# Sparse attention with a mixture of experts on one core: where the norm scale is applied, and which engine makes the rest of the up-weights

## The chip, the cores and the metric

One core of a Trainium2 chip runs the whole program. The metric is the device time in microseconds of one execution. The engines are PE (TensorE, matmuls), DVE (VectorE), ACT (ScalarE), POOL (GpSimd) and SP (SyncE, which issues DMAs); each runs its own list of instructions in order, and they wait for each other by semaphores.

## What is computed

The input is 4 sequences of 1024 rows of 128 values. The program is an attention part, a LayerNorm, an expert part and a second LayerNorm:

```python
scores = q @ k.T / sqrt(128)            # causal, per sequence
attn = softmax(only the 8 largest scores of a row)
x = layernorm(x + concat(local_msgs, attn @ v) @ Wo + bo)
xn = x * norm_scale * rsqrt(mean(x * x) + 1e-6)   # norm_scale: one value per column
r = xn @ w_router.T                     # 8 experts, the best 2 of each row
u, gate = split(xn @ w_up[e].T)         # w_up[e]: 512 x 128
y = (u * silu(gate)) @ w_down[e].T
x = layernorm(x + sum over the 2 experts of weight * y)
```

The norm scale is 128 values, one for each of the 128 columns of `xn`. The product with `w_up` sums over these columns, so the scale can be on the rows or on the weights.

## The kernel before

The 4096 rows are 32 tiles of 128. First come the local messages and q, k, v in chunks of 512 rows (to about 48 us). Then a loop over steps `u` does the attention of one tile per step: `top8`, `take8` and `probs` on DVE, `exps` on ACT, and on PE the scores, the transposes of the probabilities and the product with v. Every other sequence is walked backwards, so the width of a tile's scores goes up from 128 to 1024 and down again; it is widest around steps 23 and 24. Every four tiles are a group; some steps later the group is normed, routed to experts, and its rows are sent to buckets in DRAM (`send`, eight indirect DMAs by POOL, L1366). The step in which each part of this is done stands in the table `HOPS`. In steps 29 to 31 DVE also makes a table of the first 32 expert tiles (`table_first`, in small parts between the steps). SP reads it and fetches rows; then 71 beats follow, one tile of 128 rows of one expert in each: transpose (L539), store as `xgh` (ACT, L776) and `xgl` (DVE, L1158), up matmuls (L549 to L551), gate, down matmuls (L569), and a scatter of the result by POOL (L1379). The second norm ends the kernel.

The up product is made of rounded parts for accuracy. The weights `wup` are kept as a rounded part `wuph` (in the memory of the tile `spare`) and the rest `wupl` (it overwrites `wup`); the rows likewise as `xgh` and `xgl`. `up(j)` adds three products: `xgl` with `wuph`, `xgh` with `wupl`, `xgh` with `wuph`. In the kernel before, the scale, column 3 of the tile `cols`, is multiplied into the weights. ACT rounds one expert's 512 columns in each of the steps 20 to 27 (`round_up`, L698); two steps later (`ROUND_LAG`), in steps 22 to 29, DVE makes the rest (`rest_of_up`, L912). It stands right behind `probs` (L935) of the step. Each part signals a semaphore, `S_wh` and `S_wl`; the first `up` waits for eight of `S_wl`.

The order on every engine is written out by hand. On POOL the sends of the groups 0 to 5 follow one another, each waiting for the positions of its group (L1045, DVE); then come the scatters of the first results, the sends of the groups 6 and 7, and the other scatters. SP fetches the first expert rows when the table is there (`S_taba`) and the scatters of the first five sends have landed.

On DVE, L969, L973 and L979 are the three steps of a refined inverse root, whose first value is ACT's (L730). L1009 marks the chosen experts, and L947 adds the attention's result to the residual. The first two, L979, L1009 and L935 read two tiles of SBUF; `top8` (L920) and `take8` (L929) read the scores in PSUM. Before step 0 POOL sums the messages with adds of its own (L1339, L1343), beside which DVE runs L882 (one input in PSUM, one in SBUF).

Of the kernel before, what the change touches and what calls it, by code (L numbers as in the profile page):

```python
# [5 lines left out]
P = 128  # L6
# [6 lines left out]
EXPERTS, HIDDEN = 8, 256  # L13
# [35 lines left out]
def build(nc, io):  # L49
    F32, BF16 = mybir.dt.float32, mybir.dt.bfloat16  # L50
# [6 lines left out]
    with ctx:  # L57
# [159 lines left out]
        def early_qkv(c):  # L217
            return range(c * AHEAD_QKV * 3 // CHUNKS, (c + 1) * AHEAD_QKV * 3 // CHUNKS)
        ROUND_STEP = 20
        ROUND_LAG = 2  # L220

        def tile_of(u):
            return ORDER[u][0] * BT + ORDER[u][1]
# [407 lines left out]
        def _(act):  # L631
# [60 lines left out]
            def round_up(e):  # L692

                if e == 0:
                    act.wait_ge(S_fu, 16)
                    act.wait_ge(S_l, CHUNKS)
                at = slice(e * PIECE, (e + 1) * PIECE)
                ac(wuph[:, at], wup[:, at], ACT.Identity, scale=cols[:, 3:4]).then_inc(S_wh, 1)  # L698

            nc.scalar.preload_act_table_set("natural_log_exp_and_others")  # L700
            act.wait_ge(S_c, 16 * CLOADS)
# [69 lines left out]
            def store_rows(j):  # L771
                act.wait_ge(S_gt, j + 1)
                if j >= 2:
                    act.wait_ge(S_uu, j - 1)

                ac(xgh[:, j % 2, :], PS[:, 0, 0:P], ACT.Copy).then_inc(S_gs, 1)  # L776

            def silu(j):
                act.wait_ge(S_uu, j + 1)
# [81 lines left out]
        def _(dve):  # L861
# [37 lines left out]
            for c in range(CHUNKS):  # L899
# [5 lines left out]
                        store_v(n // 3, 4 + n % 2)  # L905
                if c >= 2:
                    basis(c - 2)

            def rest_of_up(e):
                dve.wait_ge(S_wh, e + 1)  # L910
                at = slice(e * PIECE, (e + 1) * PIECE)
                stt(wupl[:, at], wup[:, at], cols[:, 3:4], wuph[:, at].bitcast(F32), ALU.mult, ALU.subtract).then_inc(S_wl, 1)  # L912

            dve.wait_ge(S_c, 16 * CLOADS)
            def top8(u):
# [237 lines left out]
            def rest_of_rows(j):  # L1153

                dve.wait_ge(S_gs, j + 1)
                if j >= 2:
                    dve.wait_ge(S_uu, j - 1)
                tt(xgl[:, j % 2, :], PS[:, 0, 0:P], xgh[:, j % 2, :].bitcast(F32), ALU.subtract).then_inc(S_gl, 1)  # L1158

            def skips(j):  # L1160
                dve.wait_ge(S_g[j % RING], nth(j))
# [28 lines left out]
            for u in range(STEPS):  # L1190
                if u + 1 < TILES:
                    top8(u + 1)
                table_now(u, 0)
                if 3 <= u < TILES + 1:
                    tile_stats(u - 3)
                if u < TILES:
                    recip_sum(u)
                table_now(u, 1)
                for g in due(u, "newton"):
                    newton1(g)  # L1200
                for g in due(u, "skip"):
                    skip_share(g)
                for g in due(u, "names"):
                    if g >= NG - 2:
                        rank_experts(g)
                    name_experts(g)
                if u + 1 < TILES:
                    take8(u + 1)
                table_now(u, 2)
                if 3 <= u < TILES + 1:  # L1210
                    mean_var(u - 3)
                for g in due(u, "newton"):
                    newton2(g)
                for g in due(u, "choices"):
                    onehots(g)
                for g in due(u, "weights"):
                    if g != NG - 2:
                        weight0(g)
                if u < TILES:
                    probs(u)  # L1220
                table_now(u, 3)
                if u < 2:
                    basis(CHUNKS - 2 + u)
                if u in (13, 15, 17):
                    store_v(5 + (u - 13) // 2, 1)
                if ROUND_STEP + ROUND_LAG <= u < ROUND_STEP + ROUND_LAG + EXPERTS:
                    rest_of_up(u - ROUND_STEP - ROUND_LAG)
                for g in due(u, "variances"):
                    if g < NG - 1:
                        variances(g)  # L1230
                for g in due(u, "newton"):
                    newton3(g)
                for g in due(u, "choices"):
                    choices(g)
                for g in due(u, "position"):
                    choose_rank(g)
                for g in due(u, "weights"):
                    if g != NG - 2:
                        weight1(g)
                for g in due(u, "count"):  # L1240
                    count_group(g)
                if 2 <= u < TILES + 1:
                    residual(u - 2)
                if u == TILES:
                    tile_stats(u - 2)
                    residual(u - 1)
                    mean_var(u - 2)
                    tile_stats(u - 1)
                    mean_var(u - 1)
                    variances(NG - 1)  # L1250
                for g in due(u, "newton"):
                    scale_and_shift(g)
                for g in due(u, "rank_experts"):
                    if g < NG - 2:
                        rank_experts(g)
                for g in due(u, "den"):
                    weight_den(g)
                    if g == NG - 2:
                        weight0(g)
                        weight1(g)  # L1260
                for g in due(u, "position"):
                    position(g)
                table_now(u, 4)
                if u >= TAIL_STEP:
                    beat(u - TAIL_STEP)
# [60 lines left out]
        @block.gpsimd  # L1326
        def _(pool):
            gp = nc.gpsimd

            pool.wait_ge(S_xT[2], 16)  # L1330
            mu = io["mu"].rearrange("(t p) n -> p t n", p=P)
            for k, (lo, hi) in enumerate(RLOADS):
                gp.dma_start(xres[:, lo * CT:hi * CT, :], mu[:, lo * CT:hi * CT, :]).then_inc(S_x[k], 16)

            def sum_window(c):
                pool.wait_ge(S_sil, c + 1)
                if c >= 1:
                    pool.wait_ge(S_loc, c)
                gp.tensor_tensor(sum2, sils[c % 2][:, 0:2, :], sils[c % 2][:, 2:4, :], ALU.add).then_inc(S_s2, 1)  # L1339
                pool.wait_ge(S_s2, c + 1)  # L1340
                if c >= 2:
                    pool.wait_ge(S_l, c - 1)
                gp.tensor_tensor(locT[:, c % 2, :], sum2[:, 0, :], sum2[:, 1, :], ALU.add).then_inc(S_loc, 1)  # L1343

            for c in range(CHUNKS):
                sum_window(c)

            pool.wait_ge(S_w, 16 * WLOADS)
            pool.wait_ge(S_c, 16 * CLOADS)
            gp.tensor_scalar(wr[:], wr[:], cols[:, 3:4], 1.0, ALU.mult, ALU.mult).then_inc(S_wrs, 1)  # L1350

            pool.wait_ge(S_c, 16 * CLOADS)
            def send(g):

                if g >= SLOTS:
                    pool.wait_ge(S_scat[g % SLOTS], g // SLOTS * (G * 2 * 16))
                gp.tensor_copy(rows[:, g % SLOTS, :, :, D:D + 1].bitcast(I32).rearrange("p t k o -> p t (k o)"),
                               dsts[:, g * G:(g + 1) * G, :]).then_inc(S_ds, 1)
                pool.wait_ge(S_ds, g + 1)
                pool.wait_ge(S_pi, g + 1)  # L1360
                pool.wait_ge(S_w1, g + 1)
                pool.wait_ge(S_xn, (g + 1) * G)
                pool.wait_ge(S_sk, g + 1)
                for t in range(G):
                    for k in range(2):
                        gp.indirect_dma_start(  # L1366
                            buckets, bass.IndirectOffsetOnAxis(ap=posi[:, g % SLOTS, k, t:t + 1], axis=0),
                            rows[:, g % SLOTS, t, k, :], None).then_inc(S_scat[g % SLOTS], 16)

            for g in range(NG - 2):  # L1370
                send(g)


            def scatter(j):
                pool.wait_ge(S_yo, j + 1)
                if j >= RING:
                    pool.wait_ge(S_ys[j % RING], nth(j - RING))
                settled(pool)
                gp.indirect_dma_start(  # L1379
                    ydram, bass.IndirectOffsetOnAxis(ap=row_of(j)[:, D:D + 1].bitcast(I32), axis=0),  # L1380
                    out_of(j), None, bounds_check=PAIRS - 1, oob_is_err=False).then_inc(S_ys[j % RING], 16)

            for j in range(SCATTERED_FIRST):
                scatter(j)
            send(NG - 2)
            send(NG - 1)
            for j in range(SCATTERED_FIRST, FTILES):
                scatter(j)

            for g in range(NG):  # L1390
                pool.wait_ge(S_ya[g], 32)
                gp.tensor_tensor(ya[:, g * CH:(g + 1) * CH], ya[:, g * CH:(g + 1) * CH], yb[:, g * CH:(g + 1) * CH], ALU.add).then_inc(S_f1, 1)
# [39 lines left out]
```

## Time and profile before

| | |
|---|---|
| median of 3 runs | 330.36 us (329.24 to 330.47) |
| the profiled execution | 330.15 us |
| its span, first to last instruction | 328.3 us, clock of PE 0.94 |
| PE busy | 273.4 us (83%) |
| DVE busy | 248.8 us (76%) |
| ACT busy | 205.0 us (62%) |
| POOL busy | 180.3 us (55%) |

The profile is of one execution. Busy time is the share of the whole span, and this program has stages of different kinds, so the question at each place is which engine is the late one there: the table of stretches gives the busy time by stage, the waits tell who waited for whom, and the chain that ended last joins the instructions that set the end. All times below are microseconds from the span's start.

### The profile page before, as it was taken

Reading aid. Unit: us, or ns where it says so; the run is one execution under the profiler, and the core shown is the slowest. Engines: PE = TensorE matmul, PEld = TensorE weight load, DVE = VectorE, ACT = ScalarE, POOL = GpSimd, SP = SyncE. Lnnn points to the kernel's source line nnn. Section 1 sums busy time; section 2 is a strip of 40 time slices with the busy share of each in tenths; the row PEclk is TensorE's granted clock in tenths of the full one; section 3 lists DMA queues with packets and bytes.
Section 4 is the critical chain, followed back from the end, with each engine's and each line's share of the span. In section 5 each row is a group of like instructions: output and inputs, shape, how many; then the busy total and the mean of one; then the engine's idle time right before and its main releaser. Section 6 shows DMA issues by size and latency. Waiting matters only on the chain.

```text
span 328.3 us, 7264 instructions
## 1 busy us (share of the span) xinstructions
PE 273.4 (83%) x1668; PEld 209.8 (64%) x1668; DVE 248.8 (76%) x957; ACT 205.0 (62%) x556; POOL 180.3 (55%) x175
## 2 busy tenths in 40 slices
PE   7999959989997979797787899989999999993000
PEld 4555645658785757576676777768888888882000
DVE  1477777998876999989983777887777777782395
ACT  2766864668685868685855676546566656652094
POOL 0698860000036557247645655777777777776480
PEclk9999987999999979999997999999999999999555
DMA  7861000000001531001114442113444431110895
GB/s 206 292 212 49 0 1 3 0 0 2 1 16 52 206 119 41 27 17 49 36 33 100 121 121 74 59 54 114 123 116 117 130 87 56 37 52 25 293 316 159
DMA packets 26108, 28.87 MB, mean 88 GB/s; under 512 B 5061, under 2 KB 20679, under 8 KB 25684
## 3 DMA queue, kind: packets, MB, share of 16 engines
q1 hardware_dynamic: 19044, 15.19, 16.2%
q0 software_dynamic: 4880, 10.60, 10.0%
q10 hardware_dynamic: 2144, 2.62, 2.2%
q8 instruction: 16, 0.26, 0.4%
q14 instruction: 24, 0.20, 0.2%
HBM read 17.27 MB, written 11.58 MB: 88 GB/s over the span
## 4 chain that ended last, share of the span: by engine, by line
PE 45%; DVE 18%; issue 14%; POOL 11%; ACT 4%; DMA 4%; SPq 1%; ACTq 0%; DVEq 0%; POOLq 0%
PE PS L569 8%; PE PS L549 6%; POOL spare L1339 6%; PE PS L551 5%; PE PS L550 4%; PE PS L558 4%; PE PS L476 4%; PE PS L448 4%; POOL spare L1343 3%; DVE pr L935 2%; DMA wup<-in_muT 2%; PE PS L539 2%; PE PS L463 2%; DVE st L1275 2%; PE PS L366 1%
## 5 line engine op out<-in xcount | busy, mean ns | idle before, releaser
L1366 POOL DMA_INDIRECT buckets<-rows,posi x64 | 65.6, 1025 | 89.9 <-DVE posi L1045 72.3
L780 ACT ACTIVATE sg<-PS 128x256 f32<-128x256 f32 x71 | 27.3, 385 | 33.9 <-PE PS L551 33.5
L1379 POOL DMA_INDIRECT expert_out<-sil,xg x39 | 38.3, 983 | 18.2 <-issue 9.5
L1151 DVE TENSOR_TENSOR hh<-PS,sg 128x256 f32<-128x256 f32 x71 | 30.1, 424 | 22.1 <-ACT sg L780 21.2
L569 PE MATMUL PS<-wdn,hT 128*128 x284 | 44.2, 278 | 0.7 <-DVE sil L1170 0.6
L476 PE MATMUL PS<-vp,pT 128*128 128x128 f32 x288 | 38.8, 281 | 4.2 <-DVE xres L947 3.5
L448 PE MATMUL PS<-kT,qT 128*128 128x512 f32 (+3 forms) x96 | 39.4, 523 | 1.6 <-issue 1.6
L476 PEld LDWEIGHTS PS<-vp,pT 128*128 128x128 f32 x288 | 35.1, 194 | 6.3 <-issue 5.0
L569 PEld LDWEIGHTS PS<-wdn,hT 128*128 128x128 f32 x284 | 37.2, 191 | 1.7 <-issue 1.3
L1379 POOL DMA_INDIRECT expert_out<-pr,ex x32 | 31.4, 980 | 9.8 <-issue 7.6
L549 PE MATMUL PS<-spare,xgl 128*128 x71 | 35.5, 499 | 0.8 <-DVE hh L1151 0.2
L710 ACT ACTIVATE ex<-PS,nbias 128x128 f32<-128x128 f32 (+7 forms) x32 | 23.7, 741 | 17.1 <-DVE pr L929 8.0
L463 PE MATMUL PS<-ident,pr 128*128 128x128 f32 x144 | 22.4, 283 | 8.5 <-DVE pr L935 8.0
L776 ACT ACTIVATE xgh<-PS 128x128 fp32r<-128x128 f32 x71 | 19.7, 278 | 15.0 <-PE PS L539 9.2
L551 PE MATMUL PS<-spare,xgh 128*128 x71 | 28.4, 401 | 0.0
L550 PE MATMUL PS<-wup,xgh 128*128 x71 | 28.4, 399 | 0.0
L558 PE MATMUL PS<-ident,hh 128*128 128x128 f32 x142 | 27.4, 275 | 0.7 <-DVE hh L1151 0.6
L463 PEld LDWEIGHTS PS<-ident,pr 128*128 128x128 f32 x144 | 16.3, 146 | 18.1 <-DVE pr L935 13.7
L723 ACT ACTIVATE pT<-PS 128x512 f32<-128x512 f32 (+3 forms) x48 | 21.6, 485 | 9.5 <-PE PS L463 9.3
L784 ACT ACTIVATE hT<-PS 128x256 f32<-128x256 f32 x71 | 26.9, 379 | 1.0 <-PE PS L558 0.9
L920 DVE MAX8 top<-PS 128x8 f32<-128x128 f32 (+7 forms) x32 | 24.2, 756 | 4.1 <-PE PS L450 4.0
L558 PEld LDWEIGHTS PS<-ident,hh 128*128 128x128 f32 x142 | 19.0, 140 | 12.8 <-issue 2.9
(177 smaller groups left out, 632.7 us busy)
## 6 DMA issues: line engine op xcount, KB each, us to landing
xg<-buckets SPq DMA_DIRECT2D x39, 65.5 KB, 2.1
ex<-buckets SPq DMA_DIRECT2D x32, 65.5 KB, 1.9
wup<-in_wupT SPq DMA_DIRECT2D x1, 2048.0 KB, 9.7
qT<-expert_out SPq DMA_DIRECT2D x8, 256.0 KB, 6.6
kT<-expert_out ACTq DMA_DIRECT2D x8, 256.0 KB, 7.3
out<-kT SPq DMA_DIRECT2D x8, 256.0 KB, 2.4
wup<-in_muT SPq DMA_DIRECT2D x1, 1024.0 KB, 9.4
xres<-in_mu POOLq DMA_DIRECT2D x2, 512.0 KB, 5.5
```

The lines of the kernel that those rows point to most:

```text
L448: mm(score(u % 2, w)[:, c0:c0 + n], qT[:, seq * N + i * P:seq * N + i * P + P], kT[:, seq * N + c0:seq * N + c0 + n], start=True, stop=c0 ...
L463: last = nc.tensor.transpose(PS[:, 4 + q % 2, (m - g * CT) * P:(m - g * CT + 1) * P], pr[:, slot, m * P:(m + 1) * P], ident[:])
L476: last = mm(PS[:, 6, 0:D], pT[:, q % 4, (m - g * CT) * P:(m - g * CT + 1) * P], vp[:, seq * N + m * D:seq * N + (m + 1) * D], start=m == 0 ...
L549: mm(PS[:, 1 + j % 2, :], xgl[:, j % 2, :], wuph[:, w], start=True, stop=False)
L550: mm(PS[:, 1 + j % 2, :], xgh[:, j % 2, :], wupl[:, w], start=False, stop=False)
L551: mm(PS[:, 1 + j % 2, :], xgh[:, j % 2, :], wuph[:, w], start=False, stop=True).then_inc(S_uu, 1)
L558: last = nc.tensor.transpose(PS[:, 3, k * P:(k + 1) * P], hh[:, j % 2, k * P:(k + 1) * P], ident[:])
L569: last = mm(PS[:, 4, 0:D], hT[:, j % 2, k * P:(k + 1) * P], wdn[:, bass.ds(e * HIDDEN + k * D, D)], start=k == 0, stop=k == 1)
L780: ac(sg[:, j % 2, :], PS[:, 1 + j % 2, HIDDEN:2 * HIDDEN], ACT.Silu).then_inc(S_si, 1)
L1151: tt(hh[:, j % 2, :], PS[:, 1 + j % 2, 0:HIDDEN], sg[:, j % 2, :], ALU.mult).then_inc(S_h, 1)
L1366: gp.indirect_dma_start(buckets, bass.IndirectOffsetOnAxis(ap=posi[:, g % SLOTS, k, t:t + 1], axis=0), rows[:, g % SLOTS, t, k, :], None). ...
L1379: gp.indirect_dma_start(ydram, bass.IndirectOffsetOnAxis(ap=row_of(j)[:, D:D + 1].bitcast(I32), axis=0), out_of(j), None, bounds_check=PAI ...
```

## The change

The scale moves from the weights to the rows. `round_up` on ACT becomes a plain copy that rounds. The store of the turned rows on ACT (`store_rows`) multiplies by the scale, and so does `rest_of_rows` on DVE, which goes from an operation on two tiles to one with a scalar per partition as well. With that the rest of the up-weights is a plain difference of two tiles of SBUF, and it moves from DVE to POOL. `RESTS` names the experts whose rest is made after each send: 0 to 3 after send 2, 4 and 5 after send 3, 6 and 7 after send 4.

```diff
-        ROUND_LAG = 2
+        RESTS = {2: (0, 1, 2, 3), 3: (4, 5), 4: (6, 7)}
...
-                ac(wuph[:, at], wup[:, at], ACT.Identity, scale=cols[:, 3:4]).then_inc(S_wh, 1)
+                ac(wuph[:, at], wup[:, at], ACT.Copy).then_inc(S_wh, 1)
...
-                ac(xgh[:, j % 2, :], PS[:, 0, 0:P], ACT.Copy).then_inc(S_gs, 1)
+                ac(xgh[:, j % 2, :], PS[:, 0, 0:P], ACT.Identity, scale=cols[:, 3:4]).then_inc(S_gs, 1)
...
-            def rest_of_up(e):
-                dve.wait_ge(S_wh, e + 1)
-                at = slice(e * PIECE, (e + 1) * PIECE)
-                stt(wupl[:, at], wup[:, at], cols[:, 3:4], wuph[:, at].bitcast(F32), ALU.mult, ALU.subtract).then_inc(S_wl, 1)
...
-                tt(xgl[:, j % 2, :], PS[:, 0, 0:P], xgh[:, j % 2, :].bitcast(F32), ALU.subtract).then_inc(S_gl, 1)
+                stt(xgl[:, j % 2, :], PS[:, 0, 0:P], cols[:, 3:4], xgh[:, j % 2, :].bitcast(F32), ALU.mult, ALU.subtract).then_inc(S_gl, 1)
...
-                if ROUND_STEP + ROUND_LAG <= u < ROUND_STEP + ROUND_LAG + EXPERTS:
-                    rest_of_up(u - ROUND_STEP - ROUND_LAG)
...
+            def rest_of_up(e):
+                pool.wait_ge(S_wh, e + 1)
+                at = slice(e * PIECE, (e + 1) * PIECE)
+                gp.tensor_tensor(wupl[:, at], wup[:, at], wuph[:, at].bitcast(F32), ALU.subtract).then_inc(S_wl, 1)
+
             for g in range(NG - 2):
                 send(g)
+                for e in RESTS.get(g, ()):
+                    rest_of_up(e)
```

On DVE, step 23 of the loop before, from the replacement of the eight largest scores to the sum of the choices. `rh` and `rstd` belong to the inverse root, `oh` and `tally` to the choice of experts, and `pr` are the probabilities:

```order
L929 MATCH_REPLACE pr<-top,PS 128x1024
L958 BN_AGGR mv<-stats 128x2
L973 SCALAR_TENSOR_TENSOR rh<-rsq,vv 128x8
L1009 TENSOR_TENSOR oh<-iota,ri 128x64
L935 SCALAR_TENSOR_TENSOR pr<-pr,ex 128x1024
L912 SCALAR_TENSOR_TENSOR wup<-wup,cols,spare 128x512
L979 SCALAR_TENSOR_TENSOR rstd<-rh,r 128x8
L1014 TENSOR_TENSOR tally<-oh 128x32
```

The same place on DVE now:

```order
L924 MATCH_REPLACE pr<-top,PS 128x1024
L953 BN_AGGR mv<-stats 128x2
L968 SCALAR_TENSOR_TENSOR rh<-rsq,vv 128x8
L1004 TENSOR_TENSOR oh<-iota,ri 128x64
L930 SCALAR_TENSOR_TENSOR pr<-pr,ex 128x1024
L974 SCALAR_TENSOR_TENSOR rstd<-rh,r 128x8
L1009 TENSOR_TENSOR tally<-oh 128x32
```

The instruction on `wup` between the probabilities and `rstd` is gone; the line numbers behind it are smaller by five.

On POOL, the sends 2 to 5 before (each is a copy of row numbers and eight scatters), up to the first scatters of results:

```order
L1357 COPY rows<-dsts 128x8
L1366 DMA buckets<-rows,posi 33792x131 x8
L1357 COPY rows<-dsts 128x8
L1366 DMA buckets<-rows,posi 33792x131 x8
L1357 COPY rows<-dsts 128x8
L1366 DMA buckets<-rows,posi 33792x131 x8
L1357 COPY rows<-dsts 128x8
L1366 DMA buckets<-rows,posi 33792x131 x8
L1379 DMA expert_out<-sil,xg 8192x128 x9
```

And the same stretch of POOL now:

```order
L1350 COPY rows<-dsts 128x8
L1359 DMA buckets<-rows,posi 33792x131 x8
L1366 TENSOR_TENSOR wup<-wup,spare 128x512 x4
L1350 COPY rows<-dsts 128x8
L1359 DMA buckets<-rows,posi 33792x131 x8
L1366 TENSOR_TENSOR wup<-wup,spare 128x512 x2
L1350 COPY rows<-dsts 128x8
L1359 DMA buckets<-rows,posi 33792x131 x8
L1366 TENSOR_TENSOR wup<-wup,spare 128x512 x2
L1350 COPY rows<-dsts 128x8
L1359 DMA buckets<-rows,posi 33792x131 x8
L1379 DMA expert_out<-sil,xg 8192x128 x9
```

Four, two and two differences stand behind the sends 2, 3 and 4, each batch ahead of the copy of the next send. In the kernel after, L1366 is this difference and L1359 the scatter of a send.

## Rows read from the trace of the kernel before

**Rows 1.** Stretches: start:end, length, busy of PE PEld DVE ACT POOL, PEclk, DMA, GB/s.

```profile
129.50:140.00 10.50, 8.32 (x58) 6.23 (x57) 10.46 (x44) 7.35 (x20) 3.35 (x4) 1.00 0.09 28
140.00:150.00 10.00, 9.48 (x70) 7.89 (x70) 8.89 (x35) 7.48 (x18) 5.50 (x5) 1.00 0.09 28
...
230.00:292.00 62.00, 61.96 (x400) 51.85 (x399) 48.04 (x159) 37.56 (x119) 47.37 (x49) 1.00 0.34 93
```

**Rows 2.** Waits of DVE from 129 to 163 us: total us, times, longest.

```profile
DVE r L996 <- ACT sc L751: 1.1, 1, 1.1
DVE totali L1082 <- ACT total L769: 0.8, 1, 0.8
```

**Rows 3.** Chain that ended last, 120 to 180 us: start us, us, what.

```profile
169.99 0.72 SPq L285
...
173.12 1.84 DMA xg<-buckets
```

**Rows 4.** Timeline of DVE, 129 to 154 us: start us, duration us, instruction.

```profile
129.83 0.74 DVE L912 SCALAR_TENSOR_TENSOR wup<-wup,cols,spare 128x512 fp32r<-128x512 f32 x1
130.50 0.23 DVE L963 TENSOR_SCALAR vv<-mv 128x4 f32<-128x4 f32 x1
...
132.57 0.14 DVE L969 TENSOR_TENSOR rsq<-r 128x8 f32<-128x8 f32 x1
...
133.41 1.21 DVE L929 MATCH_REPLACE8 pr<-top,PS 128x1024 f32<-128x1024 f32 x1
...
134.63 0.13 DVE L973 SCALAR_TENSOR_TENSOR rh<-rsq,vv 128x8 f32<-128x8 f32 x1
134.68 0.21 DVE L1009 TENSOR_TENSOR oh<-iota,ri 128x64 f32<-128x64 f32 x1
134.82 1.21 DVE L935 SCALAR_TENSOR_TENSOR pr<-pr,ex 128x1024 f32<-128x1024 f32 x1
...
153.75 0.14 DVE L969 TENSOR_TENSOR rsq<-r 128x8 f32<-128x8 f32 x1
```

**Rows 5.** Timeline of ACT, 132 to 154 us, the two inverse roots.

```profile
132.17 0.21 ACT L730 ACTIVATE r<-lnv 128x8 f32<-128x8 f32 x1
...
153.23 0.21 ACT L730 ACTIVATE r<-lnv 128x8 f32<-128x8 f32 x1
```

**Rows 6.** Timeline of DVE, 42 to 108 us.

```profile
34.41 2.28 DVE L882 TENSOR_TENSOR spare<-PS,cb 128x2048 f32<-128x2048 f32 x1
...
46.28 0.98 DVE L935 SCALAR_TENSOR_TENSOR pr<-pr,ex 128x128 f32<-128x128 f32 x1
...
107.66 0.26 DVE L935 SCALAR_TENSOR_TENSOR pr<-pr,ex 128x128 f32<-128x128 f32 x1
```

**Rows 7.** Timeline of POOL, the second fold add and the sends.

```profile
45.85 1.26 POOL L1343 TENSOR_TENSOR spare<-spare 128x512 f32<-128x512 f32 x1
...
133.29 0.21 POOL L1357 COPY rows<-dsts 128x8 int32<-128x8 int32 x1
...
144.56 1.90 POOL L1366 DMA_INDIRECT buckets<-rows,posi  x1 [0.30 <-issue]
...
154.86 0.69 POOL L1357 COPY rows<-dsts 128x8 int32<-128x8 int32 x1
...
167.38 0.97 POOL L1366 DMA_INDIRECT buckets<-rows,posi  x1 [0.30 <-issue]
```

**Rows 8.** Issues of L1366 on POOL: time to landing.

```profile
DMA to landing us min/median/max: 2.3/2.3/3.5
```

**Rows 9.** ACT, groups by form: count, busy us, mean ns, idle before.

```profile
L723 ACT ACTIVATE pT<-PS 128x128 f32<-128x128 f32 x8 | 2.2, 271 | 2.1 <-PE PS L463 2.1
...
L710 ACT ACTIVATE ex<-PS,nbias 128x128 f32<-128x128 f32 x4 | 1.5, 368 | 1.2 <-issue 1.1
```

**Rows 10.** Timeline of one beat of the expert tiles, 240 to 243.4 us.

```profile
240.76 0.29 DVE L1158 TENSOR_TENSOR xgl<-PS,xgh 128x128 fp32r<-128x128 f32 x1
...
241.59 0.14 PEld L539 LDWEIGHTS PS<-ident,xg 128*128 128x128 f32 x1
```

## The prediction

> **What bounds the kernel now.** I read the table of stretches first. From 129.5 to 140 us DVE is busy for 10.46 of 10.50 us; from 140 to 150 PE is the full one, with 9.48 of 10.00 [rows 1]. In the list of waits DVE rests only twice in 129 to 163 us: 1.1 us until ACT stores the router scores, 0.8 us until it stores the totals [rows 2]. The chain of waits then leads through DVE's tile table to SP's register loads at 169.99 us and to the first fetch of expert rows at 173.12 [rows 3]. So this attention stage is timed by DVE with short loops through PE and ACT, and the expert tiles can't start before it ends. They are PE's: busy for 61.96 of 62.00 us from 230 to 292 [rows 1]. What the attention stage gains or loses, the end gains or loses.
>
> **What goes away.** Eight L912 instructions of DVE. One records 0.74 us, but the next instruction starts 0.67 us later, at 130.50 after 129.83 [rows 4], so they take 8 x 0.67 = 5.4 us of DVE. Not all of it lies on the path; I follow them in order.
> - First, at 129.83: DVE soon needs the inverse root of ACT, made at 132.17 + 0.21 = 132.38 [rows 5], and takes it at 132.57 [rows 4]. ACT's time hangs on PE, not on L912. About 0.15 kept.
> - Second (right behind the L935 of 134.82): probabilities, then the transposes. All of it, 0.65.
> - Third and fourth (141 and 145.5): they lie ahead of the 1.1 us that DVE idles for the router scores [rows 2], in the stretch where PE is full. Nothing, 0.
> - Fifth (151.4): the next root is ready at 153.44 [rows 5] and taken at 153.75 [rows 4]. About 0.25.
> - Sixth: a straight run of DVE, 0.65. Seventh: ahead of the 0.8 us wait for the totals [rows 2], which come by way of a residual of DVE and PE; half of it, 0.35. Eighth: in the run to the table, with small waits left on PE, 0.5.
>
> The sum is 2.55 us kept on the path. Its bounds are 1.5 (only the second and the sixth, and little else) and 5.4 (no other engine gates anything).
>
> **What comes in on POOL.** Eight adds of 128x512 f32. POOL has such a one: 1.26 us, at 45.85 [rows 7]. Eight are 10.2 us. POOL itself has room for them: send 2 ends at 133.29, where the copy of send 3 begins [rows 7], and the last scatter of send 4 starts at 167.38 [rows 7] and lands 2.3 us later [rows 8], at 169.7, while SP reaches its first fetch at 173.12. That is 3.4 us of slack. So by POOL's own time the adds cost nothing. The cover is that slack; without it each us of delay would be one of the end.
>
> The cost is elsewhere. At 46.28 an L935 of 128x128 takes 0.98 us where the same form takes 0.26 [rows 6]. It reads two tiles of SBUF, and it ends at 47.26, just after POOL's add ends at 45.85 + 1.26 = 47.11. An L882 at 34.41 takes 2.28 us [rows 6] with adds of POOL beside it too: it has one input in PSUM and is not held. So DVE's instructions with two SBUF inputs stand still while POOL adds; the others don't. It also works the other way: the scatter of 144.56 takes 1.90 us where 0.97 is usual [rows 7], beside an L935 and an L912, and the copy at 154.86 takes 0.69 where that of 133.29 takes 0.21 [rows 7]. Both end shortly after the L935 beside them is over, although an L912 follows that one without a gap. So POOL gets in between two instructions of DVE that stand back to back.
>
> The Trainium skill says the same (SBUF — State Buffer, section Who interferes with whom): a DVE instruction with two SBUF inputs contends with a GpSimd instruction that reads SBUF, and whichever comes second waits in full. By that rule the adds cost what I work out below; by a model with separate ports the change would keep its whole gain. The trace agrees with the rule, with the 0.98 against 0.26 us.
>
> Now the three batches, each add about 1.3 us with its gap.
> - **Adds 0 to 3, behind send 2.** POOL runs from about 133.1 to 138.3. The first lies beside the MATCH_REPLACE of 133.41, 1.21 us, with its data in PSUM: free. Then DVE stands before L973, L1009 and L935 in a row, all of two SBUF inputs from 134.63 on [rows 4]. If POOL gets in each time, the second, third and fourth add hold DVE for 1.2 + 1.3 + 1.3 = 3.8 us. If the long L935 gets through after the second, POOL waits for it, and the rest hold DVE for some 2.8 in all. I take 3.4, since rows 7 show POOL getting in. Bounds: 0.4 (adds beside PSUM work only) and 5.1 (all four held in full). The delayed probabilities are what PE waits for next, so nothing absorbs it.
> - **Adds 4 and 5, behind send 3.** They meet DVE near the L969 of 153.75 [rows 4], in a like sequence, but half of that is on PSUM data: 1.2 us; 0 to 2.5.
> - **Adds 6 and 7, behind send 4.** They start about when the tile table is finished. If they come ahead of its last steps, each can hold it up; if behind, SP's 3 us of register loads cover them. 0.5; 0 to 2.5. PE asks for all eight only at its first up matmul, well behind.
>
> **The small edits.** The rounding on ACT loses its scale operand, which can only shorten it, off the path. The store of the turned rows gets one: Exp with a per-partition operand takes 368 ns for 128x128 and Copy 271 [rows 9], so up to 0.1 us more in each of 71 beats. L1158 on DVE becomes a three-operand form, at most 0.05 more. In a beat, xgl is ready at 240.76 + 0.29 = 241.05, and PE's next transpose loads at 241.59 [rows 10]: 0.54 of slack for 0.15. So 0; in the first ten beats, where other work is mixed in, at worst 1 us in all.
>
> **Sum.** 3.4 + 1.2 + 0.5 - 2.55 = +2.55 us. The profiled execution took 330.15 us (span 328.3 and 1.85 around it), so 332.7 for a like one; it stands 0.2 below the median of the three runs, 330.36. On the median the forecast is 332.9.
>
> **The rivals.**
> - **The adds stay beside PSUM work and the removal pays.** Where DVE's instruction is first it is POOL that waits, as the copy of 154.86 did, and POOL can afford 3.4 us. Then the time is 330.36 - 2.55 = 327.8. It decides at 0.9 us: if DVE stands still for less than that in all, the kernel is faster by over 0.5%. For it: long instructions on PSUM data (MAX and MATCH_REPLACE, 2.4 us a step at full width). Against: four adds back to back last 5.2 us, longer than any such run. The Trainium skill (SBUF — State Buffer, section Who interferes with whom) says that the order of issue decides who blocks; by its rule this case and the forecast are both possible. Chance 0.16.
> - **A wash.** Each batch holds DVE about once, 0.8 to 1.3 us, 2.6 in all: 330.4. For it: most small instructions are short, and a held step may fall into one of the two waits of [rows 2]. Chance 0.22.
> - **POOL becomes the bound.** Send 3 waits for positions that are late themselves, adds 4 and 5 put 2.6 us more in, POOL waits for DVE's L935, and send 4 lands after SP is ready. A slip of 7 us less the slack of 3.4 is +3.6: 334.0. Against it: SP's own start slips with the table. Chance 0.08.
> - **The rows' store reaches the path.** 71 x 0.15 us is 10.7 us if the slack of [rows 10] were not there; with half the beats held, 335.7 and more. Chance 0.04.
>
> **How the numbers follow.** The forecast's case has 0.50 and by itself spans 331.3 to 334.8. 0.5% is 1.65 us, about what a measurement of this kernel can tell from no change. Faster by more, below 328.7: the first rival, 0.16. Within: the wash and the low end of the forecast, 0.28. Slower: the rest, 0.56. The range runs from 328.5 to 335.8; it leaves out most of the first rival and the last one, 0.2 together.
>
> **What would show it.** In the profile after, the L935 of 128x1024 (now L930) near 134 to 139 us should last far longer than its 1.21 us, or the small L973 and L1009 (now L968 and L1004) over 1 us; the sum of such excess beside POOL's adds is the disputed number, 5.1 by me. The first fetch of expert rows should stand 2 to 3 us later than 173.12, with the expert tiles as long as before. If DVE's excess is under 1 us and the fetch is earlier, the first rival holds. If SP waits for the scatters and not for the table, the third. If the beats are longer than before, the fourth. I would also be wrong if an add that writes the rounded type costs POOL much more than 1.26 us.

## The result, and the profile after

| | before | after |
|---|---|---|
| median | 330.23 us (4 runs, 329.24 to 330.47) | 337.77 us (4 runs, 337.1 to 339.7) |
| span of the profiled execution | 328.3 us | 335.3 us |
| DVE busy | 248.8 us | 255.6 us |
| POOL busy | 180.3 us | 188.2 us |

The ratio is 1.0244 with a 95% interval of [1.0196, 1.0291]: the changed kernel is slower by 7.5 us. The direction was forecast. The size, 2.55 us, was not, and 337.77 lies above the range.

The 7.0 us of span come from two stretches. The **stage** runs from step 22's probabilities to the first transpose of fetched rows: 128.86 to 175.09 = 46.23 us before, 127.97 to 180.90 = 52.93 after, so 6.7 more. The **beats**, from the first transpose to the last, took 118.23 us before and 120.54 after, 2.3 more. The parts ahead and behind give 2.0 back. PE's first transpose of rows, in the kernel before and in the kernel after:

```profile
175.09 0.30 PE L539 MATMUL PS<-ident,xg 128*128 128x128 f32 x1 [1.09 <-DMA xg<-buckets]
180.90 0.27 PE L539 MATMUL PS<-ident,xg 128*128 128x128 f32 x1
```

The first fetch of rows was issued at 178.95 us, against 173.12 in [rows 3], and DVE's `pack`, which SP waits for, started at 175.65 (the last row of the next view) against 169.81: each step of this chain is 5.8 us later.

DVE's timeline of the kernel after, at the three batches of adds (start us, duration us, instruction):

```profile
132.29 1.22 DVE L924 MATCH_REPLACE8 pr<-top,PS 128x1024 f32<-128x1024 f32 x1
133.42 0.17 DVE L953 BATCH_NORM_AGGREGATE mv<-stats 128x2 f32<-128x6 f32 x1
133.51 3.86 DVE L968 SCALAR_TENSOR_TENSOR rh<-rsq,vv 128x8 f32<-128x8 f32 x1
137.29 0.21 DVE L1004 TENSOR_TENSOR oh<-iota,ri 128x64 f32<-128x64 f32 x1
137.43 1.21 DVE L930 SCALAR_TENSOR_TENSOR pr<-pr,ex 128x1024 f32<-128x1024 f32 x1
...
154.61 2.72 DVE L1014 TENSOR_SCALAR eden<-edif 128x4 f32<-128x4 f32 x1
157.24 0.68 DVE L915 MAX8 top<-PS 128x8 f32<-128x512 f32 x1
...
171.36 2.77 DVE L1104 CAST rowi<-rowg 1x32 int32<-1x32 f32 x1
174.05 0.21 DVE L1070 TENSOR_TENSOR tew<-tef,pow 1x32 f32<-1x32 f32 x1
...
175.65 0.15 DVE L1109 CAST pack<-packf 1x4 int32<-1x4 f32 x1
```

And POOL's timeline at the same places:

```profile
132.41 4.93 POOL L1366 TENSOR_TENSOR wup<-wup,spare 128x512 fp32r<-128x512 f32 x4
137.29 0.27 POOL L1350 COPY rows<-dsts 128x8 int32<-128x8 int32 x1
...
153.80 0.97 POOL L1359 DMA_INDIRECT buckets<-rows,posi  x1 [0.30 <-issue]
154.79 2.51 POOL L1366 TENSOR_TENSOR wup<-wup,spare 128x512 fp32r<-128x512 f32 x2
157.22 0.21 POOL L1350 COPY rows<-dsts 128x8 int32<-128x8 int32 x1
161.44 1.00 POOL L1359 DMA_INDIRECT buckets<-rows,posi  x1 [4.01 <-DVE posi L1040]
...
170.61 0.97 POOL L1359 DMA_INDIRECT buckets<-rows,posi  x1 [0.31 <-issue]
171.61 2.48 POOL L1366 TENSOR_TENSOR wup<-wup,spare 128x512 fp32r<-128x512 f32 x2
```

Read the two side by side. L968 is the old L973, 0.13 us in [rows 4]. It starts behind the MATCH_REPLACE, beside which the first add was free, and it ends when the fourth add ends, at 137.3. Nothing of DVE gets in between two adds. The second batch holds L1014 (0.16 us before) and the third L1104 (0.19 before), each to the end of its two adds. Their excess is 3.73 + 2.56 + 2.58 = 8.9 us, against the 5.1 that I named for exactly this sum. L1014 and L1104 read only one tile of SBUF. On POOL the send behind the second batch waited 4.01 us for DVE's positions, so POOL had time.

PE's timeline shows what the first hold does there (in brackets the idle time ahead, and who ended it):

```profile
138.70 1.97 PE L463 MATMUL PS<-ident,pr 128*128 128x128 f32 x8 [5.33 <-DVE pr L930]
140.46 2.28 PE L476 MATMUL PS<-vp,pT 128*128 128x128 f32 x14
```

The same two rows of the kernel before:

```profile
136.08 1.09 PE L463 MATMUL PS<-ident,pr 128*128 128x128 f32 x8 [1.82 <-DVE pr L935]
137.53 1.80 PE L476 MATMUL PS<-vp,pT 128*128 128x128 f32 x14 [0.36 <-DVE xres L947]
```

PE stood for 5.33 us instead of 1.82, and then its eight transposes took 1.97 us instead of 1.09. The table of stretches (columns as in rows 1) has a lower granted clock there, 0.91 and 0.92 of the 2.4 GHz level where [rows 1] has 1.00:

```profile
129.50:140.00 10.50, 5.17 (x32) 4.12 (x31) 10.14 (x31) 3.99 (x12) 7.43 (x8) 0.91 0.06 20
140.00:150.00 10.00, 10.00 (x77) 8.88 (x76) 7.30 (x21) 8.57 (x22) 4.17 (x5) 0.92 0.08 23
```

The chain that ended last now leads through the held instruction:

```profile
133.42 0.17 DVE mv L953
133.60 3.77 DVE rh L968
137.37 0.14 DVE oh L1004
137.51 1.15 DVE pr L930
...
138.70 1.97 PE PS L463 x8
```

Last, the groups of instructions by form for the edits of the beats and the adds (count, busy us, mean ns, idle before):

```profile
L776 ACT ACTIVATE xgh<-PS,cols 128x128 fp32r<-128x128 f32 x71 | 26.2, 368 | 13.4 <-PE PS L539 7.7
L1153 DVE SCALAR_TENSOR_TENSOR xgl<-PS,cols,xgh 128x128 fp32r<-128x128 f32 x71 | 24.8, 350 | 9.8 <-ACT xgh L776 6.1
...
L1366 POOL TENSOR_TENSOR wup<-wup,spare 128x512 fp32r<-128x512 f32 x8 | 9.9, 1273 | 0.1
```

The same view of before has 278 ns for L776 and 290 ns for L1158. The edits cost 90 and 60 ns per instruction, against estimates of up to 0.1 us and at most 0.05, and an add 1.27 us.

### The profile page after: what moved, and what is told of

The parts are those of the page before. It is cut to its first block, busy times and chain, and to the rows that moved or that the text cites. A ratio compares the mean times of both kernels' runs of the same rounds, so it can differ in the third digit from the quotient of the medians.

```text
span 335.3 us, 7264 instructions
## 1 busy us (share of the span) xinstructions
PE 276.2 (82%) x1668; PEld 211.4 (63%) x1668; DVE 255.6 (76%) x949; ACT 210.9 (63%) x556; POOL 188.2 (56%) x183
## 4 chain that ended last, share of the span: by engine, by line
PE 48%; DVE 17%; issue 14%; POOL 11%; ACT 6%; DMA 3%; SPq 1%; ACTq 0%; DVEq 0%; POOLq 0%
PE PS L569 8%; PE PS L549 6%; POOL spare L1332 6%; PE PS L476 5%; PE PS L448 5%; PE PS L551 4%; PE PS L550 4%; PE PS L558 4%; PE PS L463 3%; POOL spare L1336 3%; DVE pr L930 2%; PE PS L539 2%; DVE st L1268 2%; DMA wup<-in_muT 2%; ACT rows L740 1%
## 5 line engine op out<-in xcount | busy, mean ns | idle before, releaser
L1359 POOL DMA_INDIRECT buckets<-rows,posi x64 | 63.9, 999 | 90.5 <-DVE posi L1040 72.9
L476 PE MATMUL PS<-vp,pT 128*128 128x128 f32 x288 | 39.7, 285 | 2.2 <-DVE xres L942 1.6
L476 PEld LDWEIGHTS PS<-vp,pT 128*128 128x128 f32 x288 | 36.3, 199 | 3.4 <-issue 1.9
L463 PE MATMUL PS<-ident,pr 128*128 128x128 f32 x144 | 23.3, 291 | 16.5 <-DVE pr L930 16.2
L549 PE MATMUL PS<-spare,xgl 128*128 x71 | 34.9, 492 | 1.0 <-DVE hh L1146 0.4
L776 ACT ACTIVATE xgh<-PS,cols 128x128 fp32r<-128x128 f32 x71 | 26.2, 368 | 13.4 <-PE PS L539 7.7
L463 PEld LDWEIGHTS PS<-ident,pr 128*128 128x128 f32 x144 | 17.0, 150 | 26.2 <-DVE pr L930 21.6
L1153 DVE SCALAR_TENSOR_TENSOR xgl<-PS,cols,xgh 128x128 fp32r<-128x128 f32 x71 | 24.8, 350 | 9.8 <-ACT xgh L776 6.1
```

The lines of the kernel that those rows point to most:

```text
L463: last = nc.tensor.transpose(PS[:, 4 + q % 2, (m - g * CT) * P:(m - g * CT + 1) * P], pr[:, slot, m * P:(m + 1) * P], ident[:])
L476: last = mm(PS[:, 6, 0:D], pT[:, q % 4, (m - g * CT) * P:(m - g * CT + 1) * P], vp[:, seq * N + m * D:seq * N + (m + 1) * D], start=m == 0 ...
L549: mm(PS[:, 1 + j % 2, :], xgl[:, j % 2, :], wuph[:, w], start=True, stop=False)
L1359: gp.indirect_dma_start(buckets, bass.IndirectOffsetOnAxis(ap=posi[:, g % SLOTS, k, t:t + 1], axis=0), rows[:, g % SLOTS, t, k, :], None). ...
```

## The experiments

The runs of before that stood beside the experiments had medians of 330.5 to 331.3 us; every ratio is against the ones taken beside it. "Stage" and "beats" are stretches of the profiled execution. One execution differs from the next: in two of the changed kernel step 22 was reached at 127.97 and at 125.73 us, and the stage took 52.93 and 54.70. So the ratios carry the totals, and a stretch shows the place of a difference, but not its size to better than 1 or 2 us. Diffs are against the changed kernel, unless said.

### Which part costs: adds or scale

`e1_rows_dve` keeps the scale on the rows, and makes the rests on DVE at their old places:

```diff
-        RESTS = {2: (0, 1, 2, 3), 3: (4, 5), 4: (6, 7)}
+        ROUND_LAG = 2
+        RESTS = {}
...
+            def rest_on_dve(e):
+                dve.wait_ge(S_wh, e + 1)
+                at = slice(e * PIECE, (e + 1) * PIECE)
+                tt(wupl[:, at], wup[:, at], wuph[:, at].bitcast(F32), ALU.subtract).then_inc(S_wl, 1)
...
+                if u - ROUND_STEP - ROUND_LAG in range(EXPERTS):
+                    rest_on_dve(u - ROUND_STEP - ROUND_LAG)
```

> The scale on the rows as in the changed kernel, but the rest of the up-weights stays on DVE at its old places (two steps behind the rounding), as a plain difference. Theory A (two costs: POOL's adds hold DVE in the attention stage, and the longer stores of the rows cost 2.3 us over the 71 beats, first to last transpose of rows 118.2 us before, 120.5 after): this run keeps only the second, 332.5 us, beats 120.5 us, first transpose of rows as before. Rival B (the slack of 0.54 us in a beat covers the stores, and the longer beats come from something the adds set off): 330.2 us, beats 118.2.

Measured: 333.08 us, ratio 1.0052 [1.0013, 1.0091], stage 45.74. The stage is no longer than before, so its 6.7 us come with the move of the differences to POOL. The scale on the rows is not free either: by the ratio it costs 0.4 to 3.0 us.

`e2_first_batch` (`RESTS = {2: (0, 1, 2, 3)}`, 4 to 7 on DVE) and `e11_second_batch` (`RESTS = {3: (4, 5)}`, the others on DVE) put one batch alone on POOL.

> Adds 0 to 3 on POOL behind send 2, the other four rests on DVE at their old places. Theory A: the first batch alone holds DVE for the length of the batch less its first 1.1 us, 3.7 us, and PE's clock falls after the wait; against the run with all rests on DVE 3.5 us more: 336. Rival C (the first batch is mostly absorbed by the wait for the router scores at 147 us, and batches 2 and 3 carry the cost): within 1.5 us of the run with all rests on DVE.

> Only adds 4 and 5 on POOL, behind send 3; the other six rests on DVE. Theory A: one hold of 2.6 us, less 0.5 us of removed DVE work; against the run with all rests on DVE (ratio 1.0052) 2 us more, 334.5 us. Rival: a hold of 2.6 us that is absorbed, under 0.7 us more.

Measured: ratio 1.0149 [1.0073, 1.0226] and stage 50.02 for the first batch, 1.0161 [1.0095, 1.0228] and stage 49.47 for the second. Against e1 that is 4.3 and 3.7 us of stage. Two adds cost nearly as much as four. Of the four one lies free beside a MATCH_REPLACE, so they hold DVE for 3.7 us; the two hold it for 3.0, longer than they last. The 3.6 us that e11 has above e1 by the ratios is more than the 2 us that I expected. DVE in e11:

```profile
154.70 0.17 DVE L959 BATCH_NORM_AGGREGATE mv<-stats 128x2 f32<-128x6 f32 x1
154.79 3.13 DVE L974 SCALAR_TENSOR_TENSOR rh<-rsq,vv 128x8 f32<-128x8 f32 x1
157.85 0.17 DVE L1024 RECIPROCAL rows<-eden 128x4 f32<-128x4 f32 x1
```

POOL beside it:

```profile
154.41 0.97 POOL L1367 DMA_INDIRECT buckets<-rows,posi  x1 [0.30 <-issue]
155.39 2.50 POOL L1374 TENSOR_TENSOR wup<-wup,spare 128x512 fp32r<-128x512 f32 x2
```

The hold is longer than the two adds: it begins 0.6 us ahead of their recorded start, while the scatter is still on POOL. Whether POOL's recorded start is late or the scatter already blocks is open. The stage grew by 0.5 us (e2) and 0.7 us (e11) more than the hold, although four and two instructions had left DVE; that is open too. No run has the third batch alone.

### Which instructions are held

In `e6_den_act` the one-input L1014, which the second batch held, is made by ACT:

```diff
+                ac(eden[:, g % 2], edif[:, g % 2], ACT.Copy, bias=1.0).then_inc(S_en, 1)
...
-                ts(eden[:], edif[:, g % 2], 1.0, None, ALU.add).then_inc(S_en, 1)
```

> The changed kernel, with 1 + exp made by ACT instead of the TENSOR_SCALAR on DVE that stood for 2.72 us at the second batch. Theory A3 (TENSOR_SCALAR with one input in SBUF is held by the adds too, while MAX on PSUM, BN_STATS and RECIPROCAL are not): in its place DVE runs MAX, BN_STATS and RECIPROCAL beside the adds and is held only at the next two-input instruction or TENSOR_SCALAR, for 1.5 us or less instead of 2.6; about 1 us faster, 336.8. Rival (any DVE instruction on SBUF is held): BN_STATS or another takes the hold, and the time is 337.8.

Measured: ratio 1.0276 [1.0242, 1.0311], so no gain. Its timeline of DVE beside the second batch, which POOL made from 156.23 to 158.73:

```profile
156.04 0.69 DVE L919 MAX8 top<-PS 128x8 f32<-128x512 f32 x1
156.65 0.28 DVE L951 BATCH_NORM_STATS2 stats<-xres 128x6 f32<-128x128 f32 x1
156.84 0.15 DVE L940 RECIPROCAL rl<-lsum 128x1 f32<-128x1 f32 x1
157.38 1.39 DVE L968 TENSOR_TENSOR rsq<-r 128x8 f32<-128x8 f32 x1 [0.39 <-ACT r L730]
158.69 0.08 DVE L928 MATCH_VALUE_LOAD pr<-top,PS 128x8 f32 x1
```

With L1014 away, MAX8, BATCH_NORM_STATS2 and RECIPROCAL run beside the adds at their usual lengths, the last two with their one input in SBUF. The next one with two inputs is held, for less time. So one input in SBUF doesn't decide it by itself: the TENSOR_SCALAR L1014 was held and these were not. Whether it is the operation or the shape isn't shown (the RECIPROCAL has one column here and L1014 four). The gain from the shorter hold, 1.3 us, doesn't show in the total.

`e9_after_again` is the changed kernel once more, as a yardstick.

> The changed kernel once more, as the measure for the others of this set: 337 to 339 us, three holds of DVE of 3.7, 2.6 and 2.6 us, last forty beats 64.1 us.

Measured: ratio 1.0239 [1.0186, 1.0293], with holds of 3.85, 2.72 and 2.82 us. The third now fell on another instruction: `L1102`, with two inputs, instead of the cast. What is caught depends on where DVE is; the length varies little, from 2.72 to 3.13 us for two adds in all runs in which DVE was caught at their start.

### When the adds run

`e3_spread` puts the adds one by one between scatters (the key is the send and the scatter in it):

```diff
+        RESTS = {(2, 3): (0,), (2, 7): (1,), (3, 0): (2,), (3, 2): (3,), (3, 4): (4,), (3, 6): (5,), (4, 1): (6,), (4, 3): (7,)}
...
+                        for e in RESTS.get((g, 2 * t + k), ()):
+                            rest_of_up(e)
```

> The eight adds one by one between the scatters of the sends 2, 3 and 4, never two back to back. Theory A (a waiting DVE instruction is not let in between adds that stand back to back, so a run of adds holds it for the whole run): no hold lasts over 1.3 us, some 0.6 us on average, 4 to 5 us in all instead of 8.9, 334 to 335 us. Rival D (the cost is by add, whatever stands between): 8.9 us of holds as in the changed kernel, 337.8 us.

Measured: ratio 1.0128 [1.0044, 1.0212], about 3.8 us less than the changed kernel, though the two intervals overlap a little. In the profiled execution (340.18 us, the slowest of the four) four of the eight adds held DVE, for 1.3 to 1.7 us each and 6.1 us in all, and the other four lay beside work that isn't held. I had expected no hold over 1.3 us. The longest, where the usual length is 0.94 us:

```profile
154.04 2.64 DVE L930 SCALAR_TENSOR_TENSOR pr<-pr,ex 128x768 f32<-128x768 f32 x1
```

`e4_timed` lets POOL make six of them, in pairs, each pair behind a wait for the residual that stands ahead of DVE's PSUM work or of an idle time; DVE makes the last two:

```diff
+        RESTS = {(2, 1): (0, 1), (2, 7): (2, 3), (3, 0): (4, 5)}
+        AFTER_TILE = (20, 20, 23, 23, 24, 24)
...
             def rest_of_up(e):
                 pool.wait_ge(S_wh, e + 1)
+                pool.wait_ge(S_y, AFTER_TILE[e])
```

> Adds 0 to 5 on POOL in pairs, each pair waiting for the residual behind which DVE works on PSUM data (MAX and MATCH_REPLACE) or idles; rests 6 and 7 on DVE. Theory A: the holds are under 1 us in all, about 1.5 us of the removed DVE work is kept, and the longer stores of the rows still cost 2.3 us: 330.5 to 331.5 us. Rival E (POOL is late with its sends and sets the start of the expert tiles): first transpose of rows 2 to 3 us later than before, 333 us or more.

Measured: 330.38 us, ratio 0.9948 [0.9900, 0.9997], stage 44.63. POOL's timeline of it:

```profile
137.83 2.50 POOL L1359 TENSOR_TENSOR wup<-wup,spare 128x512 fp32r<-128x512 f32 x2 [4.34 <-ACT spare L700]
```

And DVE beside this pair:

```profile
137.72 0.96 DVE L922 MAX8 top<-PS 128x8 f32<-128x768 f32 x1
138.59 0.28 DVE L954 BATCH_NORM_STATS2 stats<-xres 128x6 f32<-128x128 f32 x1
138.78 0.15 DVE L943 RECIPROCAL rl<-lsum 128x1 f32<-128x1 f32 x1
138.84 0.08 DVE L931 MATCH_VALUE_LOAD pr<-top,PS 128x8 f32 x1
138.90 0.95 DVE L931 MATCH_REPLACE8 pr<-top,PS 128x768 f32<-128x768 f32 x1
139.77 0.18 DVE L960 BATCH_NORM_AGGREGATE mv<-stats 128x2 f32<-128x6 f32 x1
139.85 1.43 DVE L937 SCALAR_TENSOR_TENSOR pr<-pr,ex 128x896 f32<-128x896 f32 x1
```

Both adds lie beside work that is not held, and only the last instruction loses 0.4 us. The next pair cost 0.6 us of hold, the first nothing. The adds themselves are thus cheap; their place was the cost. The ten times of e4 go from 326.5 to 331.9 us, and the profiled execution is the fastest of them, so its stage of 44.63 is a good case.

`e12_timed_weights` is e4 with the scale back on the weights: for the experts 0 to 5 ACT scales `wup` in place and then rounds it, so that POOL's difference stays plain.

```diff
+                if e < 6:
+                    ac(wup[:, at], wup[:, at], ACT.Identity, scale=cols[:, 3:4]).then_inc(S_ws, 1)
+                    act.wait_ge(S_ws, e + 1)
+                    ac(wuph[:, at], wup[:, at], ACT.Copy).then_inc(S_wh, 1)
```

> The timed pairs of adds, but the scale stays on the weights, so both stores of the rows are those of the kernel before: for experts 0 to 5 ACT scales the weights in place and then rounds them, for 6 and 7 DVE makes the rest with the scale as before. Theory A4: the beats are those of the kernel before (last forty 62.5 us, where the timed kernel had 63.7) and the attention stage is that of the timed kernel plus what six more ACTIVATEs of 0.7 us cost: 328 to 329.5 us. Rival F (ACT is part of the step's loop and pays each in full): 4 us more, 332 us.

Measured: 330.03 us, ratio 0.9968 [0.9927, 1.0008], stage 46.06, beats 117.95. The beats are as before; the stage gave up what they gained. It can't be told from no change.

### The clock of PE

`e5_kept_busy` and `e10_kept_busy_20` are the changed kernel with 40 (and 10 at step 27), or 20, matmuls of the identity on PE ahead of step 23's wait, into memory that the transposes then overwrite:

```diff
+                    for _ in range(KEEP[u]):
+                        mm(PS[:, 4 + q % 2, 0:P], ident[:], ident[:], start=True, stop=True)
```

> The changed kernel, with 40 matmuls of the identity on PE ahead of its wait for the probabilities of step 23 and 10 ahead of that of step 27; their results are overwritten. Theory A2 (part of the loss is PE's clock: it idled for 5.3 us while DVE was held, and the transposes behind took 1.97 us for eight against 1.09 before): granted clock 1.0 behind the hold, the eight transposes 1.1 us, the whole kernel 1 us faster than the changed one, 336.8. Rival (the clock costs nothing, as DVE is late anyway): 337.8.

> The changed kernel with 20 matmuls of the identity ahead of PE's wait in step 23 (40 of them lasted 9.15 us, longer than the wait, so 20 end within it). Theory A2: the transposes behind the hold take 1.05 us for eight and not 1.97, the 14 products behind them 1.7 and not 2.3 us, and the kernel is 1 to 1.5 us faster than the changed one. Rival: the clock is paid back elsewhere, no difference.

Measured: 1.0280 [1.0204, 1.0355] and 1.0281 [1.0203, 1.0359]. The 40 ran for 9.15 us, past the end of the wait, so that run tells little. PE in e10 (each of these matmuls stands as two in the trace):

```profile
132.41 4.68 PE L462 MATMUL PS<-ident 128*128 128x128 f32 x40
137.91 1.09 PE L469 MATMUL PS<-ident,pr 128*128 128x128 f32 x8 [0.81 <-DVE pr L936]
138.84 1.73 PE L482 MATMUL PS<-vp,pT 128*128 128x128 f32 x14
```

The clock effect is shown: without the idle time the transposes take 1.09 us again, and the product 1.73. But the total is no better, so no cost of the clock in it is shown. The granted clock is low at other places too, and not the same ones each time: from 150 to 160 and from 160 to 170 us it was 0.91 and 0.92 in e10 and 0.92 and 0.91 in e9, and 1.00 in both in the first execution of the changed kernel. On the spot it is 0.9 us for the transposes and 0.5 for the product (1.4 in e9, where the product took 3.18 us).

### The two edits of the beats

Both are against the kernel before, with ones as the scale: `e7_beat_act` changes ACT's store, `e8_beat_dve` DVE's.

```diff
-                ac(xgh[:, j % 2, :], PS[:, 0, 0:P], ACT.Copy).then_inc(S_gs, 1)
+                ac(xgh[:, j % 2, :], PS[:, 0, 0:P], ACT.Identity, scale=one[:]).then_inc(S_gs, 1)
```

> The kernel before, with only the store of the turned rows on ACT changed: Identity with a scale operand of ones. Theory A4 (the loss of the beats comes by the chain transpose, ACT, DVE, PE's sequencer, in which 0.09 us of ACT and 0.06 us of DVE count alike): 60 percent of the longer beats, 2 us of 3.5, 332.5 us. Rival (only ACT's order matters, as silu waits behind it): all of it, 334.

> The kernel before, with only the rest of the turned rows on DVE changed: scalar_tensor_tensor with a scalar of ones. Theory A4: 40 percent of the longer beats, 1.4 us, 332 us. Rival: nothing, 330.6 us.

Measured: 0.9991 [0.9958, 1.0024] and 1.0003 [0.9970, 1.0036]. So neither total moved, where I had expected about 2 and 1.4 us. The first beats run beside the end of the attention and differ from one execution to the next (all 71 took 121.36 and 120.06 us here, in executions 2.0 and 1.4 us above their medians), so I compare the last 40. They took 62.99 and 62.65 us, against 62.53 before. Each edit alone is nearly free; together, in e1 and in the changed kernel, they took 64.04 and 64.13. The waits of 205 to 302 us of the changed kernel (total us, times, longest) have one that grew:

```profile
PEld PS L549 <- issue: 4.2, 19, 0.4
```

And of before, 199 to 294 us:

```profile
PEld PS L549 <- issue: 1.9, 7, 0.4
```

Such waits, at the first up matmul, go with the long beats: kernels whose last 40 beats took 63.7 us or more had 10 to 21 of them, the others 4 to 7. Both edits together mostly bring the long beats, though not always: e6 and e13, with both, took 63.13 and 62.99. What chooses is open, and so is whether the waits are cause or sign.

### The terms apart

`e13_short_adds` leaves the eight adds of the changed kernel 8 of 512 columns; `e14_short_rests` does the same to L912 of the kernel before. Most of the up product then lacks its rest, so they measure time alone:

```diff
-                at = slice(e * PIECE, (e + 1) * PIECE)
+                at = slice(e * PIECE, e * PIECE + 8)
```

> The changed kernel, but each of the eight differences on POOL covers only 8 of its 512 columns (so most of the up product lacks its rest), which leaves nothing to hold DVE. It measures what the change would give if POOL's adds cost nothing. By my prediction's kept gain of 2.55 us the stage from step 22's probabilities to the first transpose of rows takes 46.23 - 2.55 = 43.7 us; with the beats 2.2 us longer than before, as in the changed kernel, the ratio is 0.999 (about 330.0 us). Rival: the eight instructions taken from DVE lay in its waits, as the stage of 45.74 us with all eight still on DVE suggests by being no shorter for 0.5 us of cheaper work; then the stage stays at 45 to 46 us and the ratio is 1.004 to 1.007. I expect the first, since six adds put at chosen times left a stage of 44.63 us with some 0.8 us of holds in it.

> The kernel before, but each of the eight differences on DVE (L912) covers only 8 of its 512 columns (most of the up product lacks its rest); all else as before, the scale on the weights. It measures the removal alone. By the kept gain of 2.55 us the stage is 43.7 us, the beats stay as before (118.2 us from first to last transpose), and the time is 327.7 us, ratio 0.992. Rival: the removal is worth its full 5.4 us on DVE (stage 41, ratio 0.984), or nothing (ratio 1.00).

Measured, with a before of 330.74: e13 329.38 us, ratio 0.9962 [0.9927, 0.9996], stage 44.31, beats 119.3. e14 326.73 us, ratio 0.9882 [0.9835, 0.9929], stage 44.03, beats 117.9. So the result takes apart into three terms:

| term | worked out as | us | predicted |
|---|---|---|---|
| removal of L912 | e14 against its before | -4.0 | -2.55 |
| scale on the rows | e13 less e14 | +2.65 | 0 |
| adds on POOL | +7.54 of the changed kernel, less the -1.36 of e13 | +8.9 | +5.1 |

The three add up to the measured 7.5 us by the way they are made. What speaks for the split is that the last one equals the 8.9 us of holds in the timeline, and that the stage grew by 8.6 us from e13 (44.31) to the changed kernel (52.93). By the intervals each term is uncertain by 1.5 to 2 us, so the two equal figures agree better than they need to. The scale is the least sure: e1 puts it at 1.7 us, and the profiled executions of e13 and e14 (327.50 and 326.50, among their fastest) are only 1.0 apart.

## Why the prediction was right and wrong, step by step

**Right: the direction and the mechanism of the main cost.** POOL's adds hold DVE, and the attention stage hands that on to the end. L968 was named, with "over 1 us"; it has 3.86. The first batch was put at 3.4 and held DVE for 3.73. The first fetch came 5.8 us later, not 2 to 3. By the terms of the table the forecast missed 3.8 us on the adds and 2.65 on the scale, and had the gain 1.5 too small, which together is the 5.0 us between 2.55 and 7.5.

**Wrong: "They meet DVE near the L969 of 153.75 [rows 4], in a like sequence, but half of that is on PSUM data: 1.2 us", and 0.5 for the adds 6 and 7.** They held for 2.56 and 2.58 us. Two things failed in that step. I said that only instructions with two SBUF inputs stand still; but the TENSOR_SCALAR L1014 and the CAST L1104, with one, were held through both adds. And I took a batch for single adds with chances for DVE between them; in fact the first instruction caught stands until the last add of the batch ends, however much free work is queued behind it. Half the queue on PSUM data therefore halves nothing: MAX8 of 157.24 could have run and waited behind L1014. The Trainium skill (SBUF — State Buffer, section Who interferes with whom) says that `cast` and `tensor_scalar` can take the shared ports too, in their two-port modes. The holds of 2.72 and 2.77 us agree. I had read the page for its rule on two inputs alone. The reading that POOL gets in between two instructions of DVE doesn't hold everywhere either: in e11 the scatter of 145.13 lasted 2.50 us. Beside it DVE ran the probabilities and, without a gap, one of the differences, and the scatter ended 0.85 us behind the second; the scatter of 144.56 in the kernel before had ended 0.84 us behind the first of such two.

**Wrong: "0.54 of slack for 0.15. So 0".** The scale on the rows cost about 2.65 us by e13 and e14 and 1.7 by e1, more than the 1 us that I allowed for. The slack was measured at the next transpose's weight load, which doesn't read `xgl`. The issue waits grew elsewhere, at the first up matmul, L549, 19 times instead of 7; how the cost arises isn't settled.

**Not contradicted: the kept gain of 2.55 us.** Measured 4.0, with an interval from 2.3 to 5.5; 2.2 of it lie in the stage, near my value. In the profiled execution the other 1.5 us of e14 were there before step 22, the first step with an L912, and the changed kernel's own two executions differ by as much there. So the term fits what was measured, but how it is spread over the eight instructions was not tested.

**Missed: the clock.** PE's wait of 5.33 us took the granted clock down in this stretch (0.91, and 0.73 in a second execution), and eight transposes then took 1.97 us. I hadn't asked what a long idle time does to PE.

**The rivals.** "The adds stay beside PSUM work and the removal pays" was wrong for this placement, and e4 shows what it needs: a wait that puts the adds there. It has ratio 0.9948 with six adds. "A wash" needed holds of 2.6 us in all, and there were 8.9. "POOL becomes the bound" is out: its last scatter of send 4 was issued by 171.58, and the fetch followed DVE's pack of 175.65, as it had followed that of 169.81 before. "The rows' store reaches the path" was given 0.04; it came in part, on top of the forecast.

## What to carry to other kernels

Before work moves to POOL, list what DVE queues during it: here the first instruction of a held kind waited for the whole run of back-to-back POOL adds, and everything behind it waited too. Either place the POOL work behind a semaphore that marks DVE's PSUM work, in pieces no longer than that work, or leave it on DVE. Here even the well-placed version, e4, gained about 0.5%, of the 1.2% that the removal alone (e14) was worth. An edit of 0.1 us in each of 71 beats is judged by trying it, since a slack seen at one point of the beat isn't the slack of the others.

## What the runs showed that I had not expected

- A 1x32 CAST to int32 and a 128x4 TENSOR_SCALAR stood for 2.77 and 2.72 us beside POOL adds of two SBUF tiles; BATCH_NORM_STATS2, RECIPROCAL, MAX8 and MATCH_REPLACE8 ran there at full speed.
- A hold can begin 0.2 to 0.6 us ahead of the add's recorded start (154.61 against 154.79, 154.79 against 155.39).
- After 5.3 us of idle time PE's eight transposes took 1.97 us instead of 1.09 (behind a wait of 1.82 us), in both executions of the changed kernel.
- Two edits of a beat that cost 0.5 and 0.1 us in 40 beats each alone took 1.2 to 1.6 us together in most kernels, and 0.5 to 0.6 in two.
